# A graph network with its adjacency built on the chip: node degrees in two parts, input halves by two engines, a third output buffer

## The chip, the cores and the metric

The kernel runs on one core of a Trainium2 chip. A core has five engines with a queue of instructions each: TensorE (PE, matrix products), VectorE (DVE), ScalarE (ACT), GpSimd (POOL) and SyncE (SP, which issues most transfers here); they wait for each other by semaphores. TensorE writes its results into PSUM; all other operands lie in SBUF, a memory of 128 partitions. The metric is the time of one execution on the device, in microseconds (us), as the median of several runs. TensorE's clock has two levels, 1.2 and 2.4 GHz; the profile calls the granted level PEclk, 0.5 and 1.0.

## The reference, cut to what matters

3125 nodes with 128 features and 100,000 directed edges pass through four residual blocks, each closed by a normalization over the features: a graph convolution (GCN), a two-layer SAGE, a four-layer gated graph network (GRU), and a two-layer GCN with a gate. All of them sum over the same edges.

```python
edge_index = jnp.stack([src, dst])
x = _layernorm(x + _L0_gnn_ref(x, edge_index, ...))   # GCN
x = _layernorm(x + _L1_gnn_ref(x, edge_index, ...))   # SAGE, 2 layers
x = _layernorm(x + _L2_gnn_ref(x, edge_index, ...))   # GRU, 4 layers
x = _layernorm(x + _L3_gnn_ref(x, ..., edge_index))   # GCN, 2 layers
# the first one:
deg = segment_sum(ones, dst_with_self_loops)
dinv = deg ** (-0.5)
msg = (x @ W)[src] * (dinv[src] * dinv[dst])[:, None]
out = segment_sum(msg, dst) + b
```

## The kernel before

**The build.** The kernel first makes the dense matrix `counts` of edge counts (3125 x 3125, fp16), which stays in SBUF: partition = source within a chunk of 125, free dimension = 25 chunks of sources times 3125 destinations. Edges are sorted by destination, so the matrix is made in 79 windows of 40 destinations. VectorE writes one-hot rows for the edges (`hot`, L644), TensorE multiplies them (`add_up`, L994) and adds into PSUM; ScalarE copies a finished window into `counts` (`keep`, L1162, the last one L1181) and clears its PSUM (`clear`, L1168). Three windows are in work at a time. `win_kept` counts the copied windows. Partition 125 of `counts` receives the column sums, which are the degrees.

**The seam.** When all windows are copied, SP moves partition 125 into 25 partitions (`DEGR`, L329). TensorE turns it with 25 products of one column (L1014) into `ps[7]`, one degree per partition and chunk. VectorE adds 1 (L716), ScalarE takes the root (L1190), VectorE inverts it into `dinv` (L720). Ahead of that, VectorE works out power-of-two scales for the halves below (L673 to L688), which need a root of ScalarE's (L1187), and adds half an identity to the diagonal of `counts` (`loops`, L703), block by block. The nodes are worked on in seven blocks of 4, 4, 4, 4, 3, 3 and 3 chunks. In the stage `prep` VectorE multiplies each chunk of `x` by `dinv` (L766) and splits the block into two fp16 halves `PA[0]` and `PA[1]` (`split2`: L740 the rounded value times the scale, L741 the rest).

**The layers.** Nine stages follow: `gcn0`, `sage1`, `sage2`, three `gru`, `gru_last`, `gcn1`, `gcn2`. In each, for every block of destinations, TensorE sums over all 25 chunks and both halves (`spmm`, L1036, 50 products a block, 500 or 375 columns wide), ScalarE copies the sum out (L1212), TensorE multiplies by the weights (`dense`, L1067 in the GCN and SAGE stages), and VectorE does the rest of the block (`elem`) and the halves for the next stage. The first two blocks of a stage are interleaved over the chunks, so that its first products need the halves of the first blocks only.

**The last layer.** In `gcn2`, VectorE does for each block a bias sum `rest` (L841, L842: input halves times root degree plus bias, into an output buffer) and, once the block's product is there, `elem`: L802 adds the product, L730 to L735 normalize, and SP stores the buffer (L383). The order is `rest(0)`, then for each b `rest(b + 1)` and `elem(b)`. There are two output buffers, `U2[b % 2]`, so `rest(b)` waits for the store of block b - 2. TensorE's `dense(b)` waits until `elem(b - 1)` has read the product before (`dense_free`).

The order of the work on each engine is written out by hand: each engine runs its program in order, and what lies ahead in a queue holds what is behind.

## Time and profile before

| what | us |
|---|---|
| median of 3 runs | 1079.39 (1079.17 to 1080.14) |
| the profiled execution | 1079.51 |
| its span, first to last instruction | 1077.7 |
| TensorE busy | 940.5 (87%) |
| VectorE busy | 551.4 (51%) |
| ScalarE busy | 304.3 (28%) |
| from the last addition of the build to the first large product | 262.13 to 276.28 |
| last layer, from its first bias sum to the end | 1006.4 to 1077.7 |

The profile is that of one execution. The chain of waits follows the work that ended last back from the last instruction, step by step to what released it; a row gives a start, a length and the work. A timeline row gives what an engine did in order of time, with its line in the program; "idle before" tells how long the engine stood and what ended it. `xN` counts merged instructions. Row names are those of tensors: `counts` the matrix, `arena` the rest of SBUF, `windows` and `bank` PSUM.

### The profile page before, as it was taken

To read this page: it belongs to the slowest core of one execution; us is meant where nothing else is said; L and a number is where in the kernel's file an instruction comes from. 1 tells how busy PE (TensorE), PEld (TensorE's weight loads), DVE (VectorE), ACT (ScalarE), POOL (GpSimd) and SP (SyncE) were. 2 spreads that over 40 slices of the span, in tenths; PEclk is the share of its full clock that TensorE was granted. 3 is DMA by queue.
4 is the path that set the end of the run, shared out by engine and by line. 5 is a ranking of instruction groups with operands and counts; after the bars stand their busy time and mean duration, and the time that the engine had idled before them with its cause. 6 is when DMAs were issued, how large, how long until landed. Compare 5 with 4: busy or idle time off the path is not lost.

```text
span 1077.7 us, 14988 instructions
## 1 busy us (share of the span) xinstructions
PE 940.5 (87%) x5424; PEld 566.0 (53%) x5425; DVE 551.4 (51%) x1325; ACT 304.3 (28%) x415; POOL 22.5 (2%) x38
## 2 busy tenths in 40 slices
PE   5466665554899999999999999999999999899995
PEld 4356555443456556556545544554565455456453
DVE  8599998675557432256333332331333357544454
ACT  2114779996011111111022211211221234200000
POOL 2001000000000000000000000000000000000000
PEclk9665775555899999999999999999999999999998
DMA  5200000000000000001100000000000000000001
GB/s 134 73 6 5 10 5 5 5 5 6 15 20 25 16 1 1 8 20 27 29 1 1 1 16 1 1 1 15 1 1 21 14 15 20 12 1 1 17 20 31
DMA packets 21143, 16.26 MB, mean 15 GB/s; under 512 B 1400, under 2 KB 20277, under 8 KB 21093
## 3 DMA queue, kind: packets, MB, share of 16 engines
q1 hardware_dynamic: 20340, 14.09, 4.7%
q0 software_dynamic: 752, 1.47, 0.5%
q8 instruction: 35, 0.57, 0.2%
q14 instruction: 16, 0.12, 0.0%
HBM read 10.61 MB, written 4.79 MB: 14 GB/s over the span
## 4 chain that ended last, share of the span: by engine, by line
PE 77%; DVE 10%; issue 4%; ACT 4%; DMA 3%; POOL 0%; ACTq 0%; DVEq 0%; SPq 0%
PE windows L1036 52%; PE windows L994 7%; DVE arena L644 5%; PE windows L1059 4%; PE windows L1060 4%; PE windows L1067 2%; ACT counts L1162 2%; PE windows L1062 2%; PE windows L1061 2%; ACT windows L1168 1%; DMA out<-arena 1%; PE bank L1085 1%; PE windows L1070 1%; PE bank L1095 1%; DMA arena<-counts 1%
## 5 line engine op out<-in xcount | busy, mean ns | idle before, releaser
L1036 PE MATMUL windows<-counts,arena 125*128 125x500 f16 (+1 forms) x3150 | 610.7, 353 | 5.6 <-DVE arena L741 5.6
L1036 PEld LDWEIGHTS windows<-counts,arena 125*128 125x128 f16 x3150 | 305.8, 97 | 287.6 <-issue 8.4
L994 PE MATMUL windows<-arena 125*128 125x125 f16 x1088 | 116.7, 288 | 85.5 <-DVE arena L644 50.4
L644 DVE TENSOR_TENSOR arena<-arena 125x2000 f16<-125x2000 f16 x136 | 155.5, 1198 | 21.8 <-PE windows L994 19.3
L994 PEld LDWEIGHTS windows<-arena 125*128 125x128 f16 x1088 | 99.6, 132 | 101.6 <-DVE arena L644 83.8
L1162 ACT ACTIVATE counts<-windows 126x1000 f32 (+1 forms) x78 | 79.1, 1014 | 62.0 <-PE windows L994 62.0
L740 DVE TENSOR_SCALAR arena<-bank 125x512 f16<-125x512 f32 (+1 forms) x21 | 13.3, 634 | 156.1 <-PE bank L1085 156.1
L1212 ACT ACTIVATE arena<-windows 128x500 f32<-128x500 f32 (+1 forms) x42 | 22.6, 537 | 209.3 <-PE windows L1062 129.3
L1168 ACT ACTIVATE windows<-arena 128x1000 f32<-128x1000 f32 x76 | 76.5, 1007 | 2.4
L784 DVE TENSOR_TENSOR arena<-windows,arena 125x512 f32<-125x512 f32 (+1 forms) x14 | 8.9, 634 | 86.8 <-PE windows L1070 86.8
L1059 PE MATMUL windows<-arena 128*128 128x500 f32 (+1 forms) x112 | 51.4, 540 | 1.7 <-DVE arena L811 1.6
L1060 PE MATMUL windows<-arena 128*128 128x500 f32 (+1 forms) x112 | 51.1, 537 | 0.0
L774 DVE SCALAR_TENSOR_TENSOR arena<-windows,arena 125x128 f32<-125x128 f32 x50 | 14.3, 344 | 61.3 <-PE windows L1067 61.3
L809 DVE SCALAR_TENSOR_TENSOR arena<-windows,arena 128x500 f32<-128x500 f32 (+1 forms) x28 | 19.1, 681 | 49.3 <-ACT arena L1233 48.7
L1212 ACT ACTIVATE arena<-windows,arena 128x500 f32<-128x500 f32 (+1 forms) x21 | 13.2, 627 | 109.2 <-PE windows L1067 57.9
L1067 PE MATMUL windows<-arena 128*125 128x128 f32 x250 | 39.9, 277 | 4.3 <-DVE arena L802 3.4
L1242 ACT ACTIVATE arena<-arena 125x4 f32<-125x4 f32 (+1 forms) x28 | 8.3, 297 | 117.0 <-DVE arena L731 117.0
L1067 PEld LDWEIGHTS windows<-arena 128*125 128x125 f32 x250 | 35.5, 191 | 8.8 <-issue 4.2
L1236 ACT ACTIVATE arena<-arena 128x500 f32<-128x500 f32 (+1 forms) x28 | 18.7, 667 | 57.0 <-DVE arena L811 57.0
L1060 PEld LDWEIGHTS windows<-arena 128*128 128x128 f32 x112 | 21.2, 189 | 20.8 <-issue 14.7
L1207 ACT ACTIVATE arena<-arena 128x500 f32<-128x500 f32 (+1 forms) x14 | 8.0, 574 | 82.8 <-PE windows L1070 82.8
L1059 PEld LDWEIGHTS windows<-arena 128*128 128x128 f32 x112 | 20.7, 190 | 15.9 <-issue 10.2
(252 smaller groups left out, 709.2 us busy)
## 6 DMA issues: line engine op xcount, KB each, us to landing
arena<-in_x SPq DMA_DIRECT2D x1, 1562.5 KB
arena<-in_x SPq DMA_DIRECT2D x4, 250.0 KB
x<-arena SPq DMA_DIRECT2D x4, 250.0 KB
arena<-x SPq DMA_DIRECT2D x4, 250.0 KB
out<-arena SPq DMA_DIRECT2D x4, 250.0 KB
counts<-in_edges SPq DMA_DIRECT2D x1, 781.2 KB
edge_keys<-counts SPq DMA_DIRECT2D x1, 781.2 KB
gate_weights<-counts SPq DMA_DIRECT2D x1, 768.0 KB, 8.0
```

The lines of the kernel that those rows point to most:

```text
L644: dve.tensor_tensor(LM[:, r, :, 0:P, :], IO2.rearrange("p (a n) k -> p a n k", a=1).broadcast_to([P, SB, P, 2]), key.rearrange("p (j a k) ...
L809: step(dve.scalar_tensor_tensor(r, ps[5][:, 0:q], gb[:, 5:6], r, ALU.add, ALU.mult))
L994: pe.matmul(to[i], LM[:, r, i // 2, :, i % 2], LM[:, r, SB // 2 + i // 2, 0:WC, i % 2], start=False, stop=False, skip_group_check=True).th ...
L1036: i = pe.matmul(agg, part[:, k, :], AT[:, k, o_:o_ + m], start=k == 0 and q == 0, stop=k == NC - 1 and q == len(pin) - 1)
L1059: pe.matmul(ps[2 + g][:, 0:m], WCG[:, g * D:(g + 1) * D], AG[:, 0:m], start=True, stop=False)
L1060: pe.matmul(ps[2 + g][:, 0:m], WHH[:, g * D:(g + 1) * D], xt, start=False, stop=True)
L1061: pe.matmul(ps[4][:, 0:m], WCG[:, 2 * D:3 * D], AG[:, 0:m], start=True, stop=True)
L1062: i = pe.matmul(ps[5][:, 0:m], WHH[:, 2 * D:3 * D], xt, start=True, stop=True)
L1067: i = pe.matmul(ps[2][0:P, j * D:(j + 1) * D], AG[:, j * P:(j + 1) * P], WA, start=True, stop=True)
L1162: act.activation(ATX[:, :, bass.ds(q * (QW * W), QW * W)].rearrange("p c (m d) -> p c m d", d=W), eight(half)[0:P + 1].rearrange("p m (d c ...
L1168: act.activation(eight(half), ZR.rearrange("p (a b) -> p a b", a=1).broadcast_to([128, QW, WC]), ACT.Copy).then_inc(S["zeroed"], 1)
L1212: act.activation(AG[:, 0:m], agg, ACT.Copy, scale=scale).then_inc(S["ag_ready"], 1)
```

## The change

The degrees are turned in two parts. The first part is that of the first six blocks (`FORE` = 22 chunks, 2750 nodes); SP moves it as soon as 69 of the 79 windows are copied. The second part (3 chunks) moves when all are. Each has its own products, in two PSUM banks, and its own root and inverse; `dsc` is `dinv` times the scale of the halves. ScalarE takes the root for the scales before the loop of the build's copies, and not after it. The stage `prep` goes: ScalarE writes the first halves of a chunk, `x` times `dsc`, rounded to fp16 (`upper`), and VectorE the second ones, `x` times `dsc` minus the first (`lower`). VectorE's second part of the degrees, and the last block's diagonal, come after `lower` of six blocks. In `gcn2` a third output buffer, `RX`, whose other uses are over by then, joins the two.

```diff
+        U3 = [*U2, RX]
...
-        DEGR = at(0, N, F16, NC)
+        FORE = START[NB - 1]
+        DEGR = [at(O_AG, FORE * P, F16, NC), at(28000, (NC - FORE) * P, F16, NC)]
...
+            sp.wait_ge(S["win_kept"], -(-FORE * P // (QW * W)))
+            sp.dma_start(DEGR[0], ATX[P:P + 1, :, 0:FORE * P]).then_inc(S["deg_in0"], 16)
             sp.wait_ge(S["win_kept"], NQ)
-            sp.wait_ge(S["build_dve"], 1)
-            sp.dma_start(DEGR, counts[P:P + 1, 0:NC * N]).then_inc(S["deg_in"], 16)
+            sp.dma_start(DEGR[1], ATX[P:P + 1, :, FORE * P:N]).then_inc(S["deg_in1"], 16)
+            sp.wait_ge(S["deg_mm"], 2)
...
-                        sp.dma_start(ov[:, cs, :], U2[b % 2][:, 0:n, :]).then_inc(S[f"out_stored{b % 2}"], 16)
+                        sp.dma_start(ov[:, cs, :], U3[b % 3][:, 0:n, :]).then_inc(S[f"out_stored{b % 3}"], 16)
...
-            dve.memset(PRE, 0.0).then_inc(S["build_dve"], 1)
...
+            dve.wait_ge(S["win_kept"], -(-FORE * P // (QW * W)))
+            for b in range(NB - 1):
+                loops(1, b)
+
+            def degrees(h):
+
+                cs = (slice(0, FORE), slice(FORE, NC))[h]
+                dve.wait_ge(S["deg_mm"], h + 1)
+                deg = ps[7 - h][0:P, cs]
+                dve.tensor_scalar(sd[:, cs], deg, 1.0, None, ALU.add).then_inc(S["deg_plus"], 1)
+                step(dve.tensor_scalar(s1[:, cs], deg, 1.0, None, ALU.max))
+                dve.reciprocal(s1[:, cs], s1[:, cs])
+                dve.wait_ge(S["deg_root"], h + 1)
+                step(dve.reciprocal(dinv[:, cs], sd[:, cs]))
+                step(dve.tensor_scalar(dsc[:, cs], dinv[:, cs], sc[0:P, 0:1], None, ALU.mult), "dsc_ready")
+
+            def lower(b):
+
+                wait("upper_done", b + 1)
+                for c in range(START[b], START[b] + chunks_of(b)):
+                    i = dve.scalar_tensor_tensor(PA[1][:, c, :], XALL[:, c, :], dsc[:, c:c + 1], PA[0][:, c, :],
+                                                 ALU.mult, ALU.subtract)
+                i.then_inc(S["parts_done"], 1)
+
+            degrees(0)
+            dve.wait_ge(S["x_in"], 16)
+            for b in range(NB - 1):
+                lower(b)
+            degrees(1)
             dve.wait_ge(S["win_kept"], NQ)
...
+            loops(1, NB - 1)
+            lower(NB - 1)
...
-                u, t = U2[b % 2][:, 0:m, :], T[:, 0:m, :]
-                if b >= 2:
-                    wait(f"out_stored{b % 2}", val(f"out_stored{b % 2}", s, b - 2))
+                u, t = U3[b % 3][:, 0:m, :], T[:, 0:m, :]
+                if b >= 3:
+                    wait(f"out_stored{b % 3}", val(f"out_stored{b % 3}", s, b - 3))
...
+            def upper(blocks):
+
+                for b in blocks:
+                    for c in range(START[b], START[b] + chunks_of(b)):
+                        i = act.activation(PA[0][:, c, :], XALL[:, c, :], ACT.Copy, scale=dsc[:, c:c + 1])
+                    i.then_inc(S["upper_done"], 1)
```

On TensorE, from the last additions of the build to the first large products, the program was:

```order
L994 MATMUL windows<-arena 128x125 x7
L1006 ISA
L1006 COMPARE_AND_BRANCH
L1014 MATMUL bank<-arena 125x1 [waits deg_in]
L1014 MATMUL bank<-arena 125x1 x24
L1036 MATMUL windows<-counts,arena 128x500 [waits parts_done,loops_set]
```

And now, with L1013 the additions, L1034 the degrees and L1057 the large products:

```order
L1013 MATMUL windows<-arena 128x125 x7
L1025 ISA
L1025 COMPARE_AND_BRANCH
L1034 MATMUL bank<-arena 125x1 [waits deg_in0]
L1034 MATMUL bank<-arena 125x1 x21
L1034 MATMUL bank<-arena 125x1 [waits deg_in1]
L1034 MATMUL bank<-arena 125x1 x2
L1057 MATMUL windows<-counts,arena 128x500 [waits parts_done,loops_set]
```

The first 22 products wait for the first transfer alone; the wait for the second one stands between them and the large products.

On ScalarE, behind the last copy of the build (L1181 before, L1211 now), stood the root for the scales and the root of the degrees, and then the first layer's copies:

```order
L1181 ACTIVATE counts<-windows 126x25x5 [waits slots_done]
L1187 ACT_TABLE_LOAD
L1187 ACTIVATE arena<-arena 128x3 [waits sums_done]
L1190 ACTIVATE arena<-arena 125x25 [waits deg_plus]
L1212 ACTIVATE arena<-windows,arena 128x500 [waits scales_ready,agg_done]
```

Now:

```order
L1211 ACTIVATE counts<-windows 126x25x5 [waits slots_done]
L1220 ACTIVATE arena<-arena 125x22 [waits deg_plus]
L1196 ACTIVATE arena<-arena 125x128 [waits dsc_ready]
L1196 ACTIVATE arena<-arena 125x128 x21
L1220 ACTIVATE arena<-arena 125x3 [waits deg_plus]
L1196 ACTIVATE arena<-arena 125x128 [waits dsc_ready]
L1196 ACTIVATE arena<-arena 125x128 x2
```

The table load and the root for the scales are gone from here (they stand ahead of the copies' loop), and the first halves of all 25 chunks have come in, 22 of them ahead of the second root.

On VectorE, in the last layer, the bias sum of block 5 stood behind the closing step of block 3 with these waits:

```order
L735 TENSOR_SCALAR arena<-arena 125x128 x3
L841 TENSOR_TENSOR arena<-arena 125x384 [waits out_stored1,u_ready]
L842 SCALAR_TENSOR_TENSOR arena<-arena 125x128 [waits dve_step]
L842 SCALAR_TENSOR_TENSOR arena<-arena 125x128 x2
L802 SCALAR_TENSOR_TENSOR arena<-windows,arena 125x128 [waits dense_done,stage_w,dve_step]
```

Now (L862 for L841, L863 for L842, L823 for L802):

```order
L762 TENSOR_SCALAR arena<-arena 125x128 x3
L862 TENSOR_TENSOR arena<-arena 125x384 [waits out_stored2,u_ready]
L863 SCALAR_TENSOR_TENSOR arena<-arena 125x128 [waits dve_step]
L863 SCALAR_TENSOR_TENSOR arena<-arena 125x128 x2
L823 SCALAR_TENSOR_TENSOR arena<-windows,arena 125x128 [waits dense_done,stage_w,dve_step]
```

The order is the same; the store waited for is that of block 2 and no longer that of block 3.

## Rows read from the trace of the kernel before

**Rows 1.** Page, part 4: share of the chain by engine.

```profile
PE 77%; DVE 10%; issue 4%; ACT 4%; DMA 3%; POOL 0%; ACTq 0%; DVEq 0%; SPq 0%
```

**Rows 2.** Chain of waits, 255 to 300 us: start, length, engine and work.

```profile
258.60 3.53 PE windows L994 x32
...
262.62 7.60 DMA arena<-counts
...
270.26 2.83 PE bank L1014 x25
...
273.95 0.88 DVE arena L766 x4
...
276.28 22.93 PE windows L1036 x100
```

**Rows 3.** Timeline, 68 us and 240 to 270: start, busy time, engine, line, operation, idle before.

```profile
68.89 1.02 ACT L1162 ACTIVATE counts<-windows 126x1000 f32 x1 [25.84 <-PE windows L994]
...
241.15 1.00 ACT L1162 ACTIVATE counts<-windows 126x1000 f32 x1
...
256.42 1.20 DVE L644 TENSOR_TENSOR arena<-arena 125x2000 f16<-125x2000 f16 x1 [0.78 <-PE windows L994]
...
264.09 0.15 DVE L673 COPY arena<-arena 128x1 f32<-128x1 f32 x1 [6.46 <-ACT arena L1187]
...
266.82 2.15 DVE L703 TENSOR_TENSOR counts<-counts,arena 125x500 f16<-125x500 f16 x7
```

**Rows 4.** Stretches: length; PE, PEld, DVE, ACT, POOL busy; PEclk; DMA share, GB/s.

```profile
64.30:67.00 2.70, 1.42 (x22) 1.27 (x23) 2.70 (x4) 0.00 (x0) 1.14 (x1) 0.99 0.17 47
...
262.50:263.50 1.00, 0.00 (x0) 0.00 (x0) 0.00 (x0) 1.00 (x1) 0.00 (x0) 1.00 0.00 0
...
265.50:266.00 0.50, 0.00 (x0) 0.00 (x0) 0.42 (x4) 0.00 (x0) 0.00 (x0) 0.72 0.50 50
...
278.50:279.50 1.00, 1.00 (x5) 0.33 (x3) 0.96 (x5) 0.00 (x0) 0.00 (x0) 0.56 0.00 0
...
1067.70:1069.40 1.70, 1.54 (x6) 1.28 (x6) 1.20 (x8) 0.30 (x1) 0.00 (x0) 0.54 0.00 0
```

**Rows 5.** ScalarE's instructions by line and shape: busy us, mean ns of one.

```profile
L1236 ACT ACTIVATE arena<-arena 128x500 f32<-128x500 f32 x16 | 11.4, 712 | 27.1 <-DVE arena L811 27.1
...
L1236 ACT ACTIVATE arena<-arena 128x375 f32<-128x375 f32 x12 | 7.3, 607 | 29.8 <-DVE arena L811 29.8
```

**Rows 6.** Timeline, back-to-back runs: ScalarE at 500 us, VectorE at 1007 us.

```profile
500.22 0.52 ACT L1207 ACTIVATE arena<-arena 128x375 f32<-128x375 f32 x1 [4.67 <-PE windows L1070]
...
500.64 0.56 ACT L1212 ACTIVATE arena<-windows,arena 128x375 f32<-128x375 f32 x1
...
1007.17 1.14 DVE L842 SCALAR_TENSOR_TENSOR arena<-arena 125x128 f32<-125x128 f32 x4
```

**Rows 7.** Waits, 255 to 300 us: waiter, releaser, us, times, longest.

```profile
PEld windows L1036 <- DVE arena L741: 0.7, 2, 0.4
```

**Rows 8.** Chain of waits, last layer's end.

```profile
1061.71 3.34 DMA out<-arena
...
1065.14 0.57 DVE arena L841
...
1066.65 0.88 DVE arena L802 x3
...
1070.12 0.88 DVE arena L802 x3
```

**Rows 9.** Timeline, last layer's end.

```profile
1054.77 0.82 PE L1067 MATMUL windows<-arena 128*125 128x128 f32 x6
...
1059.37 0.89 PE L1067 MATMUL windows<-arena 128*125 128x128 f32 x6
...
1064.50 0.57 ACT L1212 ACTIVATE arena<-windows,arena 128x375 f32<-128x375 f32 x1 [3.99 <-PE windows L1036]
...
1067.77 1.54 PE L1067 MATMUL windows<-arena 128*125 128x128 f32 x6 [3.36 <-DVE arena L802]
```

More of the change, by code:

```diff
@@ L119, in build @@
             o += cnt * 4
-        dinv, s1, sd = (small[k][0:P] for k in ("dinv", "s1", "sd"))
+        dinv, s1, sd, dsc = (small[k][0:P] for k in ("dinv", "s1", "sd", "dsc"))
         mv = small["mv"][0:P].rearrange("p (c t) -> p c t", t=2)
@@ L286, in build @@
                 if kind == "gcn2":
-                    event(f"out_stored{b % 2}", k, 16)
+                    event(f"out_stored{b % 3}", k, 16)
         def val(name, s, b=None):
@@ L710, in _ @@
             step(dve.memset(EPSC, EPS))
[L711 to L720 removed]
+            dve.wait_ge(S["win_kept"], -(-FORE * P // (QW * W)))
[22 more added lines that the diff above has]
+            degrees(1)
+            dve.wait_ge(S["win_kept"], NQ)
+            loops(1, NB - 1)
+            lower(NB - 1)
+            made["parts_done"] = NB
             def each(m, fn, name=None):
@@ L763, in elem @@
                         wait("tf_done", before("tf_done", s, 0))
-                if kind == "prep":
-                    wait("x_in", 16)
-                    each(m, lambda j: dve.tensor_scalar(u[:, j, :], XALL[:, c0 + j, :], own(dinv, j), None, ALU.mult),
-                         "u_ready")
-                    split2(u, cs, pout, sc[0:P, 0:1])
-                    return
                 wait("stage_w", val("stage_w", s))
@@ L846, in _ @@
                 if STAGES[s][0] == "prep":
-                    for b in range(NB):
-                        elem(s, b)
                     continue
@@ L1008, in _ @@
                 add_up(groups * GB + i)
-            pe.wait_ge(S["deg_in"], 16)
-            for c in range(NC):
-                i = pe.matmul(ps[7][0:P, c:c + 1], DEGR[:, c * P:(c + 1) * P], ones[0:NC, 0:1], start=True, stop=True)
-            i.then_inc(S["deg_mm"], 1)
+            for h, (f, l) in enumerate(((0, FORE), (FORE, NC))):
+                pe.wait_ge(S[f"deg_in{h}"], 16)
+                for c in range(f, l):
+                    i = pe.matmul(ps[7 - h][0:P, c:c + 1], DEGR[h][:, (c - f) * P:(c - f + 1) * P], ones[0:NC, 0:1],
+                                  start=True, stop=True)
+                i.then_inc(S["deg_mm"], 1)
             def wait(name, v):
```

40 lines of the change are left out of this document (18 added, 22 removed).

## The prediction

> **What bounds the kernel now.** I read the page's chain of waits first: TensorE carries 77% of it [rows 1], and the page's slices show it idle in few places. So a change that leaves TensorE's own products alone can only shorten what stands between them. The chain in order of time shows two such places that this diff touches.
>
> The first is the seam between the build and the first layer [rows 2]. TensorE ends its last additions at 262.13 (258.60 + 3.53). Then 7.60 us of a transfer, 2.83 us of 25 small products, a few steps of VectorE, the first block's three steps of the input halves, and the first large product at 276.28: a gap of 14.15 us in which TensorE works 2.83.
>
> The second is the end of the last layer [rows 8]. VectorE waits for a store (1061.71 to 1065.05), and then does block 6's bias sum (L841), block 5's closing chain from 1066.65 and block 6's from 1070.12. Block 5's product was done at 1060.26 (1059.37 + 0.89), and for the last one TensorE waits 3.36 us for VectorE [rows 9]. There VectorE bounds.
>
> The sum is made against the profiled execution's own 1079.51 us (span 1077.7, 1.8 around it); the median of the runs shown is 1079.39, 0.12 lower.
>
> **The seam, step by step.** *First transfer.* It needs 69 of the 79 copies out of the windows (69 x 40 = 2760 columns; 2750 are wanted). Counted back from the last, the 69th is the one at 241.15 [rows 3]; it ends at 242.15. Even at the 7.60 us of the whole transfer the first part lands at 249.9, 12 us before TensorE is free. Nothing is queued behind it on SP but the second part. It costs nothing, and its cover is the rest of the build.
>
> *VectorE's part.* Its last one-hot ends at 257.62, but its scales start at 264.09, since the square root that they need stood behind ScalarE's last copy [rows 3]. With the root taken before the build's copies, the 15 small steps (264.09 to 266.82, 2.73 us) follow the one-hots, and six blocks' diagonals take 22/24 of 2.15, so 1.97 us: VectorE is ready at about 262.35. ScalarE's root and table load move to about 50 us, where it waits 25.8 us for its first copy at 68.89 [rows 3].
>
> *First degrees.* TensorE starts 22 small products at about 262.2. At the lower clock 25 took 2.83, 0.113 each, and 22 would take 2.5. But the granted clock stands at 1.00 in this stretch, since the last additions had raised it [rows 4]; at 0.99, earlier in the build, 22 products with a load of 125 columns each took 1.42. I take 1.4: done at 263.6. VectorE is ready 1.25 us before, so it isn't late. From the last small product (273.09) to the first step with dinv (273.95) went 0.86 [rows 2]; the added multiplication by the scale is one more small step (2.73 / 15 = 0.18). The scaled degrees stand at 264.65.
>
> *Halves of the first block.* ScalarE's activations with a pointer operand take 607 ns at 375 columns and 712 at 500 [rows 5], which is 0.84 ns a column and 0.40 us at 128. A following one begins 0.42 after one of 0.52 [rows 6], so each further one adds 0.30: four take 1.30, with a hand-off until 266.0. VectorE's four two-operand steps take 1.14 as at 1007.17 [rows 6], and with 0.1 for the hand-off to TensorE the first large product starts at 267.3, against 276.28 [rows 2]. **Gain 9.0.** Bounds: the products at the lower clock, 1.1 less; ScalarE without overlap, 0.3 less; leaving the loop, up to 0.5 less.
>
> *The blocks behind it.* Before, a block of four took VectorE 2.2 us and TensorE waited 0.7 us for it in two places [rows 7], part of which lies under running products. Now ScalarE works at 1.2 a block beside VectorE's 1.14, and TensorE needs some 1.7 at the higher clock: **gain 0.5** (0 to 0.7).
>
> A rule of the Trainium skill speaks against this split: "ScalarE: Activation LUTs", section "Rules for kernel authors", wants multiplications on VectorE, as the faster. By it VectorE alone would do the first block's halves in 0.88 + 1.14 = 2.02 against the 2.44 worked out above, 0.4 us sooner; each further block would take 2.02 instead of 1.2, more than TensorE's 1.7, so that most of the 0.5 would be lost again. The sum stays with the split.
>
> *Second part.* It goes out when the last copy is done, at 262.62 as before, and stands in TensorE's queue ahead of the large products. Its 3 products must be done by 267.3, so it may take 4.3 us. From the nearest rows it takes between 0.9 (in proportion to bytes, 0.12 of 7.60) and 7.60. In 262.5 to 263.5 nothing moved yet [rows 4], so some 1.5 us are start and end, and 0.12 of the other 6 is 0.7: I take 2.3 and cost nil. VectorE takes its second degrees after six blocks, at about 272.5, and the seventh block is ready near 275.5; TensorE asks for it only after 88 products, past 285. SP's loads of the first layer go out behind that, still 10 us and more ahead of their use.
>
> **The last layer.** With three buffers the bias sum of block b waits for the store of block b-3. Block 4's product is done at 1055.59 [rows 9]; its closing chain takes 3.47 (1066.65 to 1070.12 for an equal block), to 1059.2; the bias sum of block 6 follows at once, as block 3's store is long done, and takes 1.51 (1065.14 to 1066.65), to 1060.7; block 5's chain runs from there to 1064.2. Now TensorE's last product waits for ScalarE, 1064.50 + 0.57 [rows 9], and starts at 1065.25. It took 1.54 with the granted clock at 0.54 after the long wait [rows 4]; after a wait of 0.8 I take the 0.89 of the block before. VectorE starts the last chain at 1066.25 instead of 1070.12. **Gain 3.8** (3.1 if the clock falls all the same). What is late next is TensorE itself.
>
> **Sum.** 9.0 + 0.5 + 3.8 = 13.3; 1079.51 - 13.3 = 1066.2. Between the two places the program is the same and TensorE-bound, so it only shifts.
>
> **Rivals.**
> *A warm start.* The large products began at half clock for some 3.1 us, until the rise near 279.4 [rows 4], after 3 us of idling. Now the pause is shorter, and 25 products lie in it. If the clock stays up, half of 3.1 is saved: 1064.6. For it: after the last additions it stood until about 265.7, 3.6 us of idling [rows 4]. Against it: the small products work for 1.6 of 5 us, and one wait of 3.4 us was enough to lose it at the end of the program. "TensorE: Matmul & The Clock Gate" of the Trainium skill (Part 1) has the slow state as the default that activity lifts, and calls the instant of the change variable from run to run; by that rule the outcome can be 1064.6. Chance 0.18.
>
> *The second part holds TensorE.* If the transfer's time goes with its 25 rows and not its bytes, it takes 7.6: landing at 270.2, products and hand-off until 270.7, 3.4 later than planned: 1069.6. For it: 25 GB/s in the trace is slow, whatever the reason. Chance 0.13.
>
> *The end gives nothing.* If another wait ends last there, 1079.5 - 9.5 = 1070.0. Against it: each step before VectorE's is listed above. Chance 0.05.
>
> *Slower: the build's copies.* Their table is now loaded with the square root's set. 79 copies and 76 clears run in the build, back to back in its second half. If they ran slower under that set, this eats the gain from 13.3 / 155 = 0.086 us each; at 0.12 the time is 1084.8. Against it: the loop's code is unchanged, and no table load stands in it. Chance 0.05, of which 0.02 lies near no change.
>
> **How the numbers follow.** Forecast 0.59, warm start 0.18, held TensorE 0.13, no gain at the end 0.05, slower copies 0.05. Predicted time: 1066.2. The range must reach the warm start with the other bounds at their better end (1064.0) and the held TensorE (1069.8, which takes in lower-clock degrees and a lower-clock last product too); it leaves out 0.1. A measurement tells about 0.2% (2.2 us) from no change. Faster 0.95, within 0.02, slower 0.03.
>
> **What would show it.** The first part's transfer issued near 242, with TensorE's small products from 262.2 to 263.6; ScalarE's halves from 264.7, first large product near 267.3; no idle weight loads on VectorE in the first hundred; the last chain 3.8 us earlier against the last layer's start, with no wait of VectorE for a store. The forecast fails if small products wait for a transfer, if VectorE's scales still end later than 263.6, or if the build before 262 grows.

## The result, and the profile after

The changed kernel takes 1068.95 us (median of 4 runs, 1068.15 to 1069.94), the kernel before, run beside it, 1079.77 (1079.17 to 1081.65). That is 10.8 us less; the ratio is 0.9897, with an interval of 0.988 to 0.9914. Its profiled execution took 1069.03, against the 1079.51 from which the forecast counted: 10.48 less where 13.3 were forecast.

Two lines of the page: how long TensorE is busy of the whole span, and the share of the chain by engine, which answers to [rows 1].

```profile
PE 941.8 (88%) x5424; PEld 565.9 (53%) x5425; DVE 545.3 (51%) x1316; ACT 312.2 (29%) x441; POOL 22.5 (2%) x38
...
PE 80%; DVE 8%; ACT 4%; issue 4%; DMA 1%; POOL 0%; ACTq 0%; DVEq 0%; SPq 0%
```

TensorE's busy time is what it was (940.5 before); its share of the chain rose from 77% to 80%. What the change took away is VectorE's and the transfers': DMA went from 3% to 1%, DVE from 10% to 8%.

The chain of waits of the changed kernel at the seam (start, length, work), which answers to [rows 2]. L1034 are the small products, L1196 ScalarE's halves, L735 VectorE's, L1057 the large products.

```profile
259.04 3.52 PE windows L1013 x32
262.56 1.52 PE bank L1034 x22
...
264.90 0.25 DVE arena L729
...
265.17 1.28 ACT arena L1196 x4
...
266.59 1.15 DVE arena L735 x4
...
267.88 23.86 PE windows L1057 x100
```

From the last addition to the first large product it is now 5.32 us (262.56 to 267.88), and it was 14.15; no transfer stands in it. But the first hundred large products take 23.86 where they took 22.93 [rows 2].

The timeline of the same place (start, busy time, engine, line, operation, idle before) shows the two transfers going out, VectorE's scales beginning, and the second small products:

```profile
242.29 0.83 SPq L331 DMA_DIRECT2D arena<-counts  x1
...
257.92 0.15 DVE L677 COPY arena<-arena 128x1 f32<-128x1 f32 x1
...
262.94 0.70 SPq L333 DMA_DIRECT2D arena<-counts  x1
...
265.39 0.33 PE L1034 MATMUL bank<-arena 25*125 25x1 f16 x3 [1.33 <-DMA arena<-counts]
```

The stretches of the changed kernel (length; busy time of PE, PEld, DVE, ACT and POOL; PEclk; DMA share, GB/s) show the clock. They answer to [rows 4]; the last is 12 products at the beginning of `gcn1`.

```profile
265.50:266.50 1.00, 0.22 (x3) 0.14 (x3) 0.00 (x0) 1.00 (x5) 0.00 (x0) 0.88 0.00 0
266.50:267.50 1.00, 0.00 (x0) 0.00 (x0) 0.91 (x4) 1.00 (x4) 0.00 (x0) 0.50 0.00 0
272.50:273.50 1.00, 1.00 (x5) 0.40 (x4) 0.91 (x6) 0.20 (x1) 0.00 (x0) 0.70 0.00 0
932.20:933.20 1.00, 1.00 (x4) 0.44 (x3) 0.00 (x0) 0.00 (x0) 0.00 (x0) 0.50 0.31 92
```

In a stretch in which the level changes once, the mean tells when: 0.88 is a fall to the lower level at 266.27 (full until then, 0.76 of the stretch), 0.70 a rise at 273.1. So the large products ran 5.2 us at the lower level before the rise. Before it was 3.1 us, with the rise at 279.4 [rows 4].

The timeline of the last layer's end, which answers to [rows 9]: L1088 are the products with the weights, L823 the sum that opens VectorE's closing chain, L1274 ScalarE's root in it, L1244 ScalarE's copy of a block's sum.

```profile
1055.30 0.32 DVE L758 BATCH_NORM_AGGREGATE arena<-arena 125x2 f32<-125x6 f32 x3
1057.31 0.57 ACT L1244 ACTIVATE arena<-windows,arena 128x375 f32<-128x375 f32 x1 [6.33 <-PE windows L1057]
1057.78 0.28 ACT L1274 ACTIVATE arena<-arena 125x3 f32<-125x3 f32 x1
...
1057.98 0.89 PE L1088 MATMUL windows<-arena 128*125 128x128 f32 x6 [0.76 <-issue]
1058.16 0.18 DVE L761 RECIPROCAL arena<-arena 125x3 f32<-125x3 f32 x1 [2.54 <-ACT arena L1274]
...
1059.27 0.87 DVE L823 SCALAR_TENSOR_TENSOR arena<-windows,arena 125x128 f32<-125x128 f32 x3
...
1061.85 0.86 DVE L762 TENSOR_SCALAR arena<-arena 125x128 f32<-125x128 f32 x3
```

VectorE no longer waits for a store here, and the last product starts 0.1 us after ScalarE's copy (1057.31 + 0.57) instead of waiting for VectorE, and takes 0.89 instead of 1.54, as forecast. In place of the store there is a wait of 2.54 us for block 5's root. It is ready to be taken at 1055.62 (1055.30 + 0.32), but stands in ScalarE's queue behind the copy of block 6's sum, which waits for TensorE until 1057.31.

**Where the 10.48 us are.** The large products start 8.40 us earlier (276.28 to 267.88). Their first hundred give back 0.93. From there the two programs run in step, 7.47 apart, until `gcn1`, where one fall of the clock costs 0.57 (below), of which 0.1 comes back later. The last layer's first products with the weights start 7.01 earlier. From there to the end of VectorE's last instruction (above) it took 59.41 and takes 55.58, so that 3.83 more are gained. Behind that instruction, 4.49 us pass to the end of the span where 4.15 did, so that 0.34 are lost. The sum is 7.01 + 3.83 - 0.34 = 10.50. The row of the changed kernel for these products, and two rows of the kernel before, its first products with the weights and VectorE's last instruction:

```profile
1007.13 1.04 PE L1088 MATMUL windows<-arena 128*125 128x128 f32 x8
```

```profile
1014.14 1.04 PE L1067 MATMUL windows<-arena 128*125 128x128 f32 x8
...
1072.69 0.86 DVE L735 TENSOR_SCALAR arena<-arena 125x128 f32<-125x128 f32 x3
```

### The profile page after: what moved, and what is told of

It is laid out like the page before. It is cut to its first block, busy times and chain, and to the rows that moved or that the text cites. A ratio compares the mean times of both kernels' runs of the same rounds, so it can differ in the third digit from the quotient of the medians.

```text
span 1067.2 us, 15001 instructions
## 1 busy us (share of the span) xinstructions
PE 941.8 (88%) x5424; PEld 565.9 (53%) x5425; DVE 545.3 (51%) x1316; ACT 312.2 (29%) x441; POOL 22.5 (2%) x38
## 4 chain that ended last, share of the span: by engine, by line
PE 80%; DVE 8%; ACT 4%; issue 4%; DMA 1%; POOL 0%; ACTq 0%; DVEq 0%; SPq 0%
PE windows L1057 55%; PE windows L1013 7%; DVE arena L649 5%; PE windows L1080 4%; PE windows L1081 4%; PE windows L1088 3%; ACT counts L1183 2%; PE windows L1083 2%; PE windows L1082 2%; ACT windows L1189 1%; PE bank L1106 1%; PE windows L1091 1%; DMA counts<-in_edges 1%; PE bank L1116 1%; DMA counts<-in_dst,counts 1%
## 5 line engine op out<-in xcount | busy, mean ns | idle before, releaser
L1057 PE MATMUL windows<-counts,arena 125*128 125x500 f16 (+1 forms) x3150 | 613.3, 353 | 4.6 <-DVE arena L768 2.4
L1057 PEld LDWEIGHTS windows<-counts,arena 125*128 125x128 f16 x3150 | 306.7, 97 | 288.1 <-issue 10.6
L1013 PE MATMUL windows<-arena 125*128 125x125 f16 x1088 | 117.5, 288 | 85.5 <-DVE arena L649 50.0
L1013 PEld LDWEIGHTS windows<-arena 125*128 125x128 f16 x1088 | 100.1, 132 | 101.7 <-DVE arena L649 82.6
L1183 ACT ACTIVATE counts<-windows 126x1000 f32 (+1 forms) x78 | 79.1, 1015 | 53.4 <-PE windows L1013 53.0
L767 DVE TENSOR_SCALAR arena<-bank 125x512 f16<-125x512 f32 (+1 forms) x21 | 13.3, 634 | 155.7 <-PE bank L1106 155.7
L1244 ACT ACTIVATE arena<-windows 128x500 f32<-128x500 f32 (+1 forms) x42 | 22.6, 538 | 209.4 <-PE windows L1083 128.9
L1189 ACT ACTIVATE windows<-arena 128x1000 f32<-128x1000 f32 x76 | 76.5, 1007 | 2.4
L795 DVE SCALAR_TENSOR_TENSOR arena<-windows,arena 125x128 f32<-125x128 f32 x50 | 14.2, 344 | 67.1 <-PE windows L1088 67.1
L1244 ACT ACTIVATE arena<-windows,arena 128x500 f32<-128x500 f32 (+1 forms) x21 | 13.2, 628 | 104.4 <-PE windows L1088 59.2
L1274 ACT ACTIVATE arena<-arena 125x4 f32<-125x4 f32 (+1 forms) x28 | 8.3, 297 | 109.6 <-DVE arena L758 109.6
L1088 PE MATMUL windows<-arena 128*125 128x128 f32 x250 | 39.0, 273 | 0.8 <-issue 0.8
L1088 PEld LDWEIGHTS windows<-arena 128*125 128x125 f32 x250 | 35.2, 188 | 4.8 <-issue 1.5
```

The lines of the kernel that those rows point to most:

```text
L1013: pe.matmul(to[i], LM[:, r, i // 2, :, i % 2], LM[:, r, SB // 2 + i // 2, 0:WC, i % 2], start=False, stop=False, skip_group_check=True).th ...
L1057: i = pe.matmul(agg, part[:, k, :], AT[:, k, o_:o_ + m], start=k == 0 and q == 0, stop=k == NC - 1 and q == len(pin) - 1)
L1088: i = pe.matmul(ps[2][0:P, j * D:(j + 1) * D], AG[:, j * P:(j + 1) * P], WA, start=True, stop=True)
L1183: act.activation(ATX[:, :, bass.ds(q * (QW * W), QW * W)].rearrange("p c (m d) -> p c m d", d=W), eight(half)[0:P + 1].rearrange("p m (d c ...
L1189: act.activation(eight(half), ZR.rearrange("p (a b) -> p a b", a=1).broadcast_to([128, QW, WC]), ACT.Copy).then_inc(S["zeroed"], 1)
L1244: act.activation(AG[:, 0:m], agg, ACT.Copy, scale=scale).then_inc(S["ag_ready"], 1)
```

## The experiments

Each time stands beside that of the kernel before, run next to it on the same chip. The changed kernel, measured twice in this way, came out 10.8 and 11.0 us under it, and the executions of one kernel spread over 1 to 6 us, so differences of half a microsecond between these rows mean nothing. Where a row has one run only, its trace carries the argument, not its time.

| kernel | us (range) | kernel before | difference | ratio (interval) |
|---|---|---|---|---|
| the change | 1068.95 (1068.15 to 1069.94) | 1079.77 | -10.8 | 0.9897 (0.988 to 0.9914) |
| seam alone | 1073.66 (1072.21 to 1074.64) | 1081.03 | -7.4 | 0.9931 (0.9914 to 0.9947) |
| third buffer alone | 1077.0 (1075.66 to 1077.59) | 1081.03 | -4.0 | 0.9958 (0.9941 to 0.9974) |
| 16 extra products | 1069.96 (1065.38 to 1071.06) | 1081.03 | -11.1 | 0.99 (0.9884 to 0.9917) |
| first transfer late | 1076.33 (one run) | 1081.03 | -4.7 | none |
| halves by VectorE alone | 1069.09 (1068.36 to 1069.66) | 1080.62 | -11.5 | 0.9893 (0.9876 to 0.991) |
| root for the scales late | 1072.95 (one run) | 1080.62 | -7.7 | none |
| block 5's root ahead | 1067.45 (one run) | 1080.62 | -13.2 | none |
| 8 extra products | 1066.57 (1064.4 to 1067.42) | 1080.62 | -14.1 | 0.9875 (0.9858 to 0.9891) |
| the change again | 1070.23 (1066.79 to 1071.45) | 1081.22 | -11.0 | 0.9889 (0.987 to 0.9908) |
| 8 extra products, root ahead | 1067.05 (1065.92 to 1067.29) | 1081.22 | -14.2 | 0.9867 (0.9851 to 0.9884) |
| 6 extra, root ahead, first block shared | 1067.52 (1067.22 to 1068.16) | 1081.22 | -13.7 | 0.9876 (0.986 to 0.9893) |

**The seam alone.** The last layer gets its two buffers back.

```diff
-        U3 = [*U2, RX]
...
-                u, t = U3[b % 3][:, 0:m, :], T[:, 0:m, :]
-                if b >= 3:
-                    wait(f"out_stored{b % 3}", val(f"out_stored{b % 3}", s, b - 3))
+                u, t = U2[b % 2][:, 0:m, :], T[:, 0:m, :]
+                if b >= 2:
+                    wait(f"out_stored{b % 2}", val(f"out_stored{b % 2}", s, b - 2))
```

> The changed kernel with the two output buffers of before in the last layer. Theory: the two places are independent, and the third buffer is worth the 3.8 us by which the last chain came sooner against the last layer's start (59.4 us from its first product by the weights to VectorE's last instruction before, 55.6 after). Then the time is 1069.0 + 3.8 = 1072.8, and VectorE waits for stores again, 3 to 4 us each. Rival: an earlier start of the last layer moves its stores too, and the third buffer is worth less: 1070 to 1071. The run is also a second look at the seam: the granted clock after the start of the large products stayed at half for 5.2 us in the changed kernel and for 3.1 before. If that is the program's doing, 5.2 comes again (large products, first hundred 23.9 us); if it depends on the instant, another value between 2 and 6 comes.

It is 7.4 us faster than the kernel before. In TensorE's timeline the large products start at 268.43, and in the waits of the last layer (waiter, what it waited for, us in all, times, longest) the stores are back:

```profile
262.12 2.50 PE L1033 MATMUL bank<-arena 25*125 25x1 f16 x22
...
268.43 23.77 PE L1056 MATMUL windows<-counts,arena 125*128 125x500 f16 x100 [2.94 <-DVE arena L734]
```

```profile
DVE arena L861 <- DMA out<-arena: 20.8, 5, 4.5
```

Here the 22 small products took 2.5 us. That is the price that the forecast gave for the lower clock, and it was at the lower level in this execution (0.50 from 262.2 to 264.6). The change run again (below) has the same 2.5, so 1.5 or 2.5 is not a property of the program: it differs between executions. The rise, though, came 5.0 us after the first large product, close to the 5.2 of the changed kernel.

**The third buffer alone.** The kernel before, with `U3` in its last layer.

```diff
+        U3 = [*U2, RX]
...
-                u, t = U2[b % 2][:, 0:m, :], T[:, 0:m, :]
-                if b >= 2:
-                    wait(f"out_stored{b % 2}", val(f"out_stored{b % 2}", s, b - 2))
+                u, t = U3[b % 3][:, 0:m, :], T[:, 0:m, :]
+                if b >= 3:
+                    wait(f"out_stored{b % 3}", val(f"out_stored{b % 3}", s, b - 3))
```

> The kernel before with the third output buffer alone. Theory: 3.8 us less, 1079.8 - 3.8 = 1076.0, with no wait of VectorE for a store and the seam as before (first large product at 276.3). Rival: the last store is slower when it follows closer on the one before it, and gives some back: 1076.4 or more.

It is 4.0 us faster. The chain at the seam is that of the kernel before, transfer and all:

```profile
263.25 7.60 DMA arena<-counts
...
276.91 23.20 PE windows L1037 x99
```

The two parts together, 7.4 + 4.0 = 11.4, make what the change brings (10.8 and 11.0), within the spread: they do not disturb each other. The rival by which the end gives nothing is refuted. The low clock at the start of the large products is not the same in every execution of the old seam either. Here it lasted 4.3 us, until 281.2, and the first hundred took 23.41; in the kernel before it was 3.1 us and 22.93 [rows 4, rows 2].

**The first transfer late.** Both transfers wait for the last window, the rest is the changed kernel.

```diff
-            sp.wait_ge(S["win_kept"], -(-FORE * P // (QW * W)))
+            sp.wait_ge(S["win_kept"], NQ)
             sp.dma_start(DEGR[0], ATX[P:P + 1, :, 0:FORE * P]).then_inc(S["deg_in0"], 16)
```

> The changed kernel with the first transfer issued only when all windows are copied, so both parts go out one behind the other. Theory: the early transfer is the larger part of the seam's gain. It then takes 22/25 of the 6 us of moving plus 1.5, landing at 269.5; 22 small products at the lower clock 2.5, and 3.8 until the first large product: 275.8 where the changed kernel has 267.9, so 1069.0 + 7.9 = 1076.9. And: the changed kernel's build ended at 262.56 where before it was 262.13. If the transfer that runs in the build causes these 0.43 us, the build ends at 262.13 here; if not, at 262.5 again. Rival: the split of the halves gives most of the gain by itself, and the time is below 1073.

Its chain has the transfer back between the additions and the small products:

```profile
258.60 3.53 PE windows L1013 x32
...
262.57 7.30 DMA arena<-counts
...
269.92 2.51 PE bank L1034 x22
...
276.23 22.95 PE windows L1057 x100
```

The large products start at 276.23, where the kernel before has 276.28 [rows 2], although halves and scales are made in the new way. From the end of the additions to the start it is 14.10 us against 5.32: of the seam's gain, sending the first transfer ahead of the build's end carries nearly all. The transfer of 22 chunks takes 7.30 us, that of all 25 took 7.60.

**The root for the scales late.** ScalarE takes it behind the copies again.

```diff
-            act.wait_ge(S["sums_done"], 1)
-            act.activation(sq, sq, ACT.Sqrt).then_inc(S["bounds_root"], 1)
             with act.Fori(0, NQ // RING - 1) as three:
...
+            act.wait_ge(S["sums_done"], 1)
+            act.activation(sq, sq, ACT.Sqrt).then_inc(S["bounds_root"], 1)
             for h, cs in enumerate((slice(0, FORE), slice(FORE, NC))):
```

> The changed kernel with the root for the scales taken behind the build's last copy again, as in the kernel before. Theory: VectorE's 15 small steps and six diagonals (4.7 us) then start after last copy, table load and root, at 264.4 and not at 257.9, and end at 269.1; degrees and first halves follow, so that the first large product starts at 272.9 instead of 267.9: 5 us more, 1074. Rival: the steps are hidden behind the small products and the second transfer; then less than 2 us more, below 1071.

A row of its timeline, and the row of its chain for the first large products:

```profile
264.64 0.15 DVE L677 COPY arena<-arena 128x1 f32<-128x1 f32 x1 [6.43 <-ACT arena L1215]
```

```profile
272.99 22.83 PE windows L1057 x100
```

VectorE waits 6.43 us for the root, and the first product starts 5.1 us later than in the changed kernel. So about 5 us of the seam's gain hang on the early root as well: the early transfer alone would bring the degrees to a VectorE that isn't ready. This run also settles a term. Its clock rose 3.1 us after the start (at 276.13, from the stretch below), as in the kernel before, and its first hundred products took 22.83 against 22.93: the faster supply of blocks is worth 0.1 us.

```profile
276.00:276.50 0.50, 0.50 (x4) 0.19 (x3) 0.50 (x3) 0.50 (x3) 0.00 (x0) 0.87 0.00 0
```

**Halves by VectorE alone.** `upper` goes; VectorE writes both halves of a block.

```diff
             def lower(b):
 
+                for c in range(START[b], START[b] + chunks_of(b)):
+                    i = dve.tensor_scalar(PA[0][:, c, :], XALL[:, c, :], dsc[:, c:c + 1], None, ALU.mult)
+                i.then_inc(S["upper_done"], 1)
                 wait("upper_done", b + 1)
...
-                    upper(range(NB - 1))
...
-            upper((NB - 1,))
```

> The changed kernel with both halves written by VectorE, four scalings and four two-operand steps a block, and none by ScalarE. Theory of the prediction: the first block is ready 0.4 us sooner (0.88 + 1.14 against 1.30 + 1.14 and a hand-off), but each further block takes 2.05 us instead of 1.2, and TensorE starves once its clock is up: the first hundred products take as long or up to 1 us longer, so about 1069 to 1069.5 where the changed kernel has 1069.0 (11 us under the kernel before). Rival: in the profile of the changed kernel TensorE ran the first 12 products at half clock for 5.2 us and used a block in 3.3 us, so nothing starves, and the earlier start is kept: 0.4 to 0.5 us less, and the split over two engines is worth nothing.

Its VectorE timeline from the first block on, and the row of its chain for the large products:

```profile
266.21 0.87 DVE L734 TENSOR_SCALAR arena<-arena 125x128 f16<-125x128 f32 x4
267.12 1.14 DVE L738 SCALAR_TENSOR_TENSOR arena<-arena 125x128 f16<-125x128 f32 x4
268.18 0.87 DVE L734 TENSOR_SCALAR arena<-arena 125x128 f16<-125x128 f32 x4
```

```profile
268.41 23.91 PE windows L1060 x100
```

The first block is ready 2.06 us after the scaled degrees (266.21 to 268.27) against 2.59 in the changed kernel (265.15 to 267.74), 0.5 sooner. The next ones follow every 1.96 us, and TensorE waits for none of them while its clock is low. From the last addition to the first large product it took 5.73 with the small products at the lower clock, where the change again (below) took 6.24 at the same clock: half a microsecond sooner without the split. In the median the kernel is 11.5 us under the kernel before where the change is 10.8 and 11.0, which is within the spread. So the split over two engines is worth nothing that can be measured here, and the loss of most of the 0.5 that the prediction expected without it did not come. How VectorE alone would do with the clock up from the start was not run. "ScalarE: Activation LUTs" of the Trainium skill, section "Rules for kernel authors", puts a multiplication on VectorE as the faster engine. The single block bears that out (0.87 for four chunks against ScalarE's 1.28), the kernel's time shows no clear gain and no loss.

**16 extra products.** TensorE multiplies data that nobody reads, 16 times 512 columns, behind the first small products.

```diff
+        WARM = at(0, 512, F16, P)
...
                 i.then_inc(S["deg_mm"], 1)
+                if h == 0:
+                    pe.wait_ge(S["win_kept"], NQ)
+                    for _ in range(16):
+                        pe.matmul(ps[4], WARM[:, 0:128], WARM, start=True, stop=True)
```

> The changed kernel with 16 extra products of 512 columns on TensorE between the first degrees and the second ones, into a PSUM bank that nobody reads; they add nothing to the result. Theory: the seam's missing gain is the clock, which fell at 266.3 and came back 5.2 us after the large products had begun. With TensorE at work from 262.5 on, the clock stays up: the 16 products take 3.4 us, the first large product still starts at 267.9, the first hundred take 21 us and not 23.9, and the time is 1069.0 - 2.6 = 1066.4. Rival: the clock falls anyway or the products come too late; then they take up to 6.8 us and hold the large ones: 1069 to 1072.

In the profiled execution they lie wholly in the pause, the clock stays up, and the hundred take 21.30:

```profile
263.09 3.63 PE L1041 MATMUL windows<-arena 125*128 125x512 f16 x16
...
266.97 21.30 PE L1062 MATMUL windows<-counts,arena 125*128 125x500 f16 x100
```

That execution took 1065.38 us, but the other three 1069.02 to 1071.06, so that nothing is gained in the median. The difference has no trace. The mean clock does speak for one reading: 0.912 in the profiled execution, 0.897 to 0.899 in the others. If the seam met the lower level there, as in the seam alone, 16 products take some 7 us instead of 3.63 (an estimate: 8 of them took 3.55 at that level, below) and hold up the large ones. That is argued, not shown.

**8 extra products.** The same with half as many: `range(8)`.

> The changed kernel with 8 extra products between the degrees, where the run with 16 came out at 1065.4 in its profile, with the clock up throughout, but at 1069 to 1071 in its other executions. Theory: in those the clock had not risen before the seam; the 16 products then took 6.8 us at half clock, 3 us longer than the room there is, and held the large ones. Eight take 3.4 us at half clock and 1.7 at full clock, both within the room: so no execution is held, and the clock is up within some 2 us of the large products' start or all along: 1.5 to 2.6 us less than the changed kernel, 12.3 to 13.4 under the kernel before, with a narrower spread. Rival: with 1.7 us of work the clock falls in the pause behind it, and the time is that of the changed kernel, 10.8 under the kernel before.

Now the median falls too: 14.1 us under the kernel before, 3.2 beyond the change.

```profile
262.04 1.90 PE L1041 MATMUL windows<-arena 125*128 125x512 f16 x8
...
265.92 21.30 PE L1062 MATMUL windows<-counts,arena 125*128 125x500 f16 x100 [1.72 <-DVE arena L736]
```

So the clock's part is shown: with it up, the first hundred products take 2.56 us less than in the changed kernel (21.30 against 23.86). The rest of the 3.2 is within the spread of the medians.

**Block 5's root ahead.** In the last layer ScalarE takes block 5's root before it waits for block 6's sum.

```diff
+                    last = STAGES[s][0] == "gcn2" and b == NB - 2
+                    if last:
+                        gates(s, b)
                     if b + 1 < NB:
                         evac(s, b + 1)
...
-                    gates(s, b)
+                    if not last:
+                        gates(s, b)
```

> The changed kernel with ScalarE's root for block 5 of the last layer ahead of its copy of block 6's sum, and not behind it. In the changed kernel this root waited 2.2 us in the queue and VectorE's last chain began 0.3 us after its product was done. Theory: block 5's chain ends 2.2 us sooner, the last chain starts 0.1 us after the last product by the weights instead of 0.4 (0.3 us gained), and block 5's store is out of the way of the last one, which then takes 3.4 us from VectorE's end and not 4.5: 1 to 1.4 us in all between the last layer's first product by the weights and the end of the span (60.1 us in the changed kernel). Rival: the last store takes what it takes by itself, and only 0.3 us are gained.

The timeline of its last layer's end:

```profile
1054.34 0.30 ACT L1274 ACTIVATE arena<-arena 125x3 f32<-125x3 f32 x1 [4.68 <-DVE arena L758]
...
1055.99 0.57 ACT L1244 ACTIVATE arena<-windows,arena 128x375 f32<-128x375 f32 x1 [1.35 <-PE windows L1057]
...
1057.69 0.87 DVE L823 SCALAR_TENSOR_TENSOR arena<-windows,arena 125x128 f32<-125x128 f32 x3 [1.88 <-PE windows L1088]
```

The root runs ahead of the copy, and VectorE now waits for the last product, 1.88 us: TensorE bounds. From the end of TensorE's sums to the end of VectorE it is 5.22 instead of 5.47, so the wait of 2.54 in the changed kernel cost 0.25; the rest of it lay beside TensorE's own work. Of the theory only the 0.3 came, as its rival has it: the last store still ends 4.47 us behind VectorE. Most of this run's distance to the changed kernel is not this edit's: its build ended at 261.60 instead of 262.56.

**The change again, and 8 extra products with the root ahead.** The changed kernel as it is, to see how far it repeats, and the two edits above (`range(8)` and the root) in one kernel.

> The changed kernel once more, beside the two below. Theory: 10.8 to 11 us under the kernel before. Its profile is one more look at the seam: large products start between 266.8 and 268.5, and the clock comes back 4.8 to 5.3 us later, as in the four profiles with this seam so far; if another value comes, the delay is a matter of the instant.

> The changed kernel with 8 extra products between the degrees and with ScalarE's root for block 5 of the last layer ahead of its copy of block 6's sum. Theory: the first is worth 3.2 us, the second 0.25, and they are independent: 14.1 to 14.4 under the kernel before. Rival: the run with eight was lucky with its clock, and the gain is 1.5 to 2 over the changed kernel: 12.5 to 13 under the kernel before.

TensorE's timeline at the seam, first that of the change again, then that of the other:

```profile
264.07 2.50 PE L1034 MATMUL bank<-arena 25*125 25x1 f16 x22
...
270.38 23.78 PE L1057 MATMUL windows<-counts,arena 125*128 125x500 f16 x100 [2.93 <-DVE arena L735]
```

```profile
264.89 3.55 PE L1041 MATMUL windows<-arena 125*128 125x512 f16 x8
...
268.76 21.30 PE L1062 MATMUL windows<-counts,arena 125*128 125x500 f16 x100
```

The stretches in which the clock rises, in the same order:

```profile
275.00:275.50 0.50, 0.50 (x3) 0.22 (x2) 0.47 (x4) 0.19 (x1) 0.00 (x0) 0.56 0.00 0
```

```profile
268.00:268.50 0.50, 0.50 (x5) 0.14 (x3) 0.50 (x3) 0.50 (x3) 0.00 (x0) 0.75 0.00 0
```

The same program ended its build 1.58 us later than the first time (264.14 against 262.56) and found the lower clock at its small products, 0.93 more. The end of its first hundred products is therefore 2.42 later. Its clock rose at 275.44, 5.1 us after the first large product, so the delay of 4.8 to 5.3 came a fifth time. In the other kernel the clock was low too, so that eight products took 3.55 us instead of 1.90. They held up nothing (from the last addition to the first large product it is 6.24 us in both kernels), and the clock was up before the large products began (rise at 268.25). The median is 3.2 under the change again, 14.2 under the kernel before: as good as the 8 products alone (14.1), so the quarter microsecond of the root doesn't show. These two are the fastest versions.

**6 extra products, and the first block's upper halves shared.** ScalarE takes two chunks of the first block, VectorE two; the root is ahead.

```diff
+                if b == 0:
+                    for c in (2, 3):
+                        i = dve.tensor_scalar(PA[0][:, c, :], XALL[:, c, :], dsc[:, c:c + 1], None, ALU.mult)
+                    step(i)
                 wait("upper_done", b + 1)
...
-                    for c in range(START[b], START[b] + chunks_of(b)):
+                    for c in range(START[b], START[b] + (chunks_of(b) if b else 2)):
```

> The same with 6 extra products, and with the first halves of block 0 shared: two chunks by ScalarE, two by VectorE. Theory: the first block is ready 1.75 us after the scaled degrees (two scalings 0.44 beside ScalarE's 0.70, four two-operand steps 1.15) instead of 2.6, so the large products start 0.85 sooner and, with the clock up, nothing starves, since ScalarE is a block ahead: 15 us under the kernel before. Rival: VectorE, now with more to do in the first block, makes TensorE wait at the second and third, 0.3 to 0.5 us, or six products are too few to hold the clock: no more than the kernel with eight.

Its timeline and its chain:

```profile
264.79 2.74 PE L1045 MATMUL windows<-arena 125*128 125x512 f16 x6
...
265.96 0.48 DVE L736 TENSOR_SCALAR arena<-arena 125x128 f16<-125x128 f32 x2
```

```profile
268.06 22.36 PE windows L1066 x100
```

The first large product came 2.10 us after the scaled degrees instead of 2.7, but the clock rose only 2.2 us after it (at 270.24), so the hundred took 22.36. What sharing gave, the clock took back: 1067.52, no better than the version above. Two things were changed at once, so it isn't shown whether six products instead of eight or the earlier start made the rise come later against the start.

## Why the prediction was right, and where its sum was off

The range held the result, and the two places and the sign of each were right; the sum was 2.8 us too high. That the range held is in part luck: its upper end was set by the second part holding TensorE (1069.6), which did not happen, and what filled that room is a low clock that lasted longer than any term allowed for. Point by point:

- **First transfer:** issued at 242.29 (242 forecast), long landed. That it carries the gain is shown by the kernel that sends it late.
- **VectorE's part:** its scales began at 257.92, its diagonals were ready at 262.59 (262.35 forecast), before the degrees came. Shown by the late root, too.
- **First degrees:** 1.52 us (1.4 forecast) in the profiled execution. In five of the ten profiled executions with an early first transfer the clock stood at its lower level here, and they took 2.4 to 2.5. I took one execution's level for the kernel's; the bound of 1.1 that I kept beside it is about what it costs (0.93 in the change again).
- **From the degrees to the first product:** 264.08 to 265.15 for the scaled degrees (1.07; 1.05 forecast), ScalarE's four halves 1.28 (1.30), VectorE's 1.15 (1.14). The seam took 5.32 where 267.3 - 262.13 = 5.17 was forecast. That the start is 8.4 and not 9.0 earlier is, for the rest, the build's end at 262.56 instead of 262.13. It lay between 260.65 and 264.14 in all executions, and at 262.13 to 262.75 in those without the early transfer, so this is spread, and no cost of the change.
- **The blocks behind it: the step that failed.** I gave 0.5 for the faster supply of blocks; the first hundred products took 0.93 longer. The run with the late root shows the supply alone at 0.1: VectorE's 0.7 [rows 7], an idle time of the weight loads, lay, by that, nearly all under running products. I had set VectorE's time for a block against the 1.7 us that TensorE needs at the higher clock; at the lower one, where the large products begin, the same eight take 3.3 (0.415 each, from the first 12 in the changed kernel), so VectorE's 2.2 was not short there. The rest is the clock. I reckoned with two cases, the 3.1 us of the kernel before [rows 4] or no lower clock at all, and a third came: 5.2 us, which is half of 2.1 more, 1.05. In the five profiles with this seam and no extra products, the late root aside, the rise came 4.8 to 5.3 us after the start, and the hundred took 23.66 to 23.91. With the seam of before it came 3.1 and 4.3 us after it in two profiles (22.93 and 23.41). So the later rise goes with the new seam, but half of the 0.93 depends on the one execution that the forecast counted from. Why the rise comes later behind the shorter pause stays open.
- **Warm start (0.18):** it happened by itself in no profiled execution. Its price was right: with 8 or 16 extra products the clock is up when the large ones begin, and the hundred take 21.30, 1.63 less than in the kernel before, where half of 3.1 was forecast. "TensorE: Matmul & The Clock Gate" of the Trainium skill, Part 1, calls the low state the default that activity lifts; the trace agrees in so far as 25 short products between 262.56 and 265.72 didn't keep the clock (0.50 at 266.5), and eight long ones beside them did. Whether the length of the products counts or the time that they fill is not shown.
- **Second part:** issued at 262.94, its products at 265.39, so some 2.4 us (2.3 forecast), done 2.2 ahead of the large ones. The rival by which it takes 7.6 and holds TensorE is refuted; that the measured time lies near its 1069.6 is a coincidence.
- **Slower copies:** refuted. The build's copies take 1015 ns each, and took 1014.
- **Between the two places** I said that the program only shifts. It lost 0.57: TensorE waits 2.44 us for VectorE at the beginning of `gcn1`, as before, but the next 12 products ran at the lower level, from 931.86 to 935.28. The products with the weights behind them start 4.23 us after the first of the 12 and did so 3.66 after it, 0.57 less; the rest lies under a wait of 0.96 for a transfer, which the kernel before had there and the changed one has not. The row of the changed kernel, and the one of the kernel before:

```profile
931.17 4.39 PE L1057 MATMUL windows<-counts,arena 125*128 125x500 f16 x12 [2.44 <-DVE arena L768]
```

```profile
938.65 2.71 PE L1036 MATMUL windows<-counts,arena 125*128 125x500 f16 x12 [2.43 <-DVE arena L741]
```

  The same wait cost the same 12 products 4.39 in the third buffer alone, whose seam is the old one. So this isn't the new seam's doing. The clock was lost there in 11 of the 13 profiles (4.16 to 4.39 for the 12 products) and kept in two (2.71), and the profile that the forecast counted from is one of the two. Why it fell in one execution and not in another stays open.
- **The last layer:** 3.83 (3.8 forecast). The third buffer alone gives 4.0. "TensorE itself is late next" was not quite so: block 5's root behind ScalarE's copy is, by 0.25, as the kernel with the root ahead shows. I had listed VectorE's chain without asking what stands ahead of its root in ScalarE's queue.
- **The last store** ends 0.34 later behind VectorE's last instruction than it did; 4.47 with the root ahead as well. The third buffer isn't the cause: with it alone the time is 4.11, and with the seam alone and two buffers 4.47. The eleven profiles of the changed kernel and its variants lie between 4.45 and 4.54. What in the rest of the change makes the difference is open.

## What to carry to other kernels

A transfer that stands between two phases is best cut where its input is complete early, with the part that must wait kept small; here that moved 22 of 25 chunks out of the path, but only because the other input of the same step (the root for the scales) was brought forward too. When a gap on TensorE shrinks, ask what its clock does there: short products in the gap didn't hold it up, a few long ones that nobody needs did, and sixteen of them gave nothing in the median. When a wait on one engine goes, walk the queues of all the engines in the chain that comes next, since its small steps may stand behind another block's copy.

## What of the hardware was not expected

- The time of the transfer out of one partition goes with its bytes more than with its number of rows: from issue to use, 25 rows of 6,250 bytes took 7.60 us, 25 rows of 5,500 bytes 7.30 (with the 750-byte rows queued right behind them), and 25 rows of 750 bytes about 2.4. It is not in proportion to the bytes. Before, I could not tell bytes from rows.
- Executions of one program differ in where the clock stands at a given instruction. The changed kernel's first small products took 1.52 us in one profile and 2.43 in another; over ten profiles with the early transfer the clock was up there in five and low in five, and 8 products of 512 columns took 1.90 us or 3.55 accordingly.
- The instant of the rise after the start of the large products varied between 2.2 and 5.3 us among the profiles in which the clock was low at their start. Each us of it is half a us of time: at 3.1, 4.3 and 5.2 us the hundred took 22.93, 23.41 and 23.86.
